# Mask bias on VectorE, inverse roots without GpSimd's power, a third rows buffer and a third mixture sum

### Which function is being tuned?

```python
# layer 0: 16 heads of 128, 8 key heads, a mask over the 128 keys of each block
scores = einsum('bhtd,bhsd->bhts', q, k) / sqrt(128)
attn = softmax(where(mask, scores, -inf))            # rows without any key give 0
# layer 3 attention: 16 heads of 16; q and k are normalised in each head
def _ln(t, w, b):                                    # mean over the 16 channels of a head
    return (t - m) * rsqrt(v + 1e-6) * w + b
q, k, k_dca = _ln(x @ Wq + bq), _ln(y_main @ Wk + bk), _ln(kv_dca[:, :, 0])
ctx = _attn(q, k, v) + _attn(q, k_dca, v_dca)        # 112 main keys, 16 others
# layer 3 feed-forward: 64 experts, 8 for each token, at most 128 rows an expert
topw, topi = top_k(softmax(x @ router_weight.T), 8)
h = silu(xe @ Wg[e]) * (xe @ Wu[e])                  # 256 -> 96
y[token] += topw * (h @ down_proj[e])                # 96 -> 256
```

### What was edited?

Four edits. The first attention's bias is built on all partitions and added to the scores in PSUM by VectorE, and the matmul with ones is gone. In the last attention the inverse root is exp(-0.5 ln v) on ScalarE, followed by one Newton step on VectorE. The buffers of routed rows (RB) and the mixture sums (AC) are three instead of two; the expert loop has 12 row buffers instead of 8 (XR), and the weights come two experts at a time instead of four (QE). The sum buffers in DRAM are also blanked at the start and read back at the end, so both grow by one.

```diff
@@ first attention, TensorE
-                else:
-                    mm(B5, ones_b[:], mask_bias[:, tok(S.of(i))], True, False)
-                    last = mm(B5[:, b * P:(b + 1) * P], q_sb[:, i % 2, b * P:(b + 1) * P], keys, A.rms, True)
+                    last = mm(B5[:, b * P:(b + 1) * P], q_sb[:, i % 2, b * P:(b + 1) * P], keys)
@@ first attention, VectorE
                 done(dve, A.s_mm, s, h)
+                if not A.rms:
+                    link(nc.vector.tensor_tensor(B5, B5, mask_bias[:, tok(S.of(h))], ALU.add))
                 link(nc.vector.tensor_reduce(mx[:, i, :], B5.rearrange("p (b k) -> p b k", b=TB), AX.X, ALU.max))
@@ start, VectorE
-        nc.vector.tensor_scalar(mask_bias[0:1, :], mask_row[0:1, :], 1.0, NEG_BIG, ALU.subtract, ALU.mult).then_inc(mask_ready, 1)
+        nc.vector.tensor_scalar(mask_bias, mask_all, 1.0, NEG_BIG, ALU.subtract, ALU.mult).then_inc(mask_ready, 1)
@@ last attention, ScalarE
+        b = due(t, VAR_AT, 4, B)
+        if b is not None:
+            done(act, l3_var_ready, b, 0)
+            nc.scalar.activation(l3_t[:, 2 + b % 2, :], l3_var[:, b % 2, :], ACT.Ln).then_inc(l3_ln_ready.sem, 1)
+            done(act, l3_ln_ready, b, 0)
+            done(act, l3_n_ready, b - 2, 0)
+            nc.scalar.activation(l3_r[:, b % 2, :], l3_t[:, 2 + b % 2, :], ACT.Exp, scale=-0.5).then_inc(l3_r_ready.sem, 1)
@@ last attention, VectorE
             done(dve, l3_r_ready, b, 0)
+            v, r, t1, t2 = l3_var[:, b % 2, :], l3_r[:, b % 2, :], l3_t[:, 0, :], l3_t[:, 1, :]
+            link = Chain(dve, l3_var_chain, b, 1)
+            link(nc.vector.tensor_tensor(t1, r, r, ALU.mult))
+            link(nc.vector.scalar_tensor_tensor(t2, t1, -0.5, v, ALU.mult, ALU.mult))
+            link(nc.vector.scalar_tensor_tensor(r, t2, 1.5, r, ALU.add, ALU.mult))
@@ rows of a pair, VectorE (the same in the routing, and in the indirect DMAs)
-            if g >= 2:
-                done(dve, rows_written[g % 2], g // 2, -1)
+            if g >= RB:
+                done(dve, rows_written[g % RB], g // RB, -1)
@@ last attention, GpSimd
-            b = due(t, VAR_AT, 4, B)
-            if b is not None:
-                done(pool, l3_var_ready, b, 0)
-                done(pool, l3_n_ready, b - 2, 0)
-                nc.gpsimd.tensor_tensor(out=l3_r[:, b % 2, :], in0=l3_var[:, b % 2, :], in1=neg_half[:, 0:32], op=ALU.pow)\
-                    .then_inc(l3_r_ready.sem, 1)
@@ sizes
-    XR = 8
+    XR = 12
-    QE = 4
+    QE = 2
+    RB = 3
+    AC = 3
@@ expert loop, GpSimd (the waits of SyncE and VectorE on earlier additions change alike)
-            done(pool, f3_added[e % 2], 0, 16 * (e // 2) - 1)
-            nc.gpsimd.indirect_dma_start(acc[e % 2], ...
+            if e >= AC:
+                done(pool, f3_added[e % AC], 0, 16 * (e // AC) - 1)
+            nc.gpsimd.indirect_dma_start(acc[e % AC], ...
@@ end, VectorE
-            nc.vector.tensor_tensor(f3_sum[0][:, b], f3_sum[0][:, b], f3_sum[1][:, b], ALU.add).then_inc(sum_chain, 1)
-            dve.wait_ge(sum_chain, j + 1)
+            for i in range(1, AC):
+                nc.vector.tensor_tensor(f3_sum[0][:, b], f3_sum[0][:, b], f3_sum[i][:, b], ALU.add).then_inc(sum_chain, 1)
+                dve.wait_ge(sum_chain, j * (AC - 1) + i)
```

### Where does the old version spend its time?

The page is one execution under the profiler, slowest core; times in us unless marked ns, Lnnn a source line. Parts: engine busy times, 40 slices in busy tenths (PEclk is TensorE's granted clock), DMA queues, the critical chain, the costliest instruction groups (busy, mean ns, idle before and its releaser), DMA issues.

```text
span 2663.4 us, 37680 instructions
## 1 busy us (share of the span) xinstructions
PE 2210.3 (83%) x11482; PEld 1545.2 (58%) x11513; DVE 1232.2 (46%) x3409; ACT 1150.0 (43%) x3509; POOL 1057.8 (40%) x899
## 2 busy tenths in 40 slices
PE   5999999789999969869999998889985878734663
PEld 4666667657667636546666565456653656523553
DVE  2433433466766653355555553433344565531212
ACT  3444444245545533346655554323332665511111
POOL 1211111033344344534445453125563357655443
PEclk8999999899999989989999999999995999866777
DMA  9999000200000034510000001436654012104877
GB/s 353 357 351 335 11 1 1 64 1 1 1 18 18 5 95 83 114 62 1 1 1 24 11 34 57 119 100 102 103 100 125 9 49 70 55 9 97 173 156 170
DMA packets 213905, 228.85 MB, mean 86 GB/s; under 512 B 30860, under 2 KB 205604, under 8 KB 212942
## 3 DMA queue, kind: packets, MB, share of 16 engines
q1 hardware_dynamic: 176462, 178.30, 22.3%
q0 software_dynamic: 37248, 48.14, 10.0%
HBM read 93.26 MB, written 141.62 MB: 88 GB/s over the span
## 4 chain that ended last, share of the span: by engine, by line
PE 25%; issue 9%; DMA 8%; POOL 7%; DVE 6%; ACT 2%; SPq 1%; POOLq 0%; DVEq 0%; ACTq 0%
PE ps L130 20%; DMA moe_sum<-work 5%; POOL f_rows L2783 4%; POOL weights L2630 2%; DMA work<-f_rows 1%; PE ps L554 1%; PE ps L582 1%; PE ps L1871 1%; PE ps L1886 1%; POOL rk L439 1%; DMA f_rows<-ctx,weights 1%; ACT work L639 1%; PE ps L408 1%; PE ps L1636 0%; DVE mx L689 0%
## 5 line engine op out<-in xcount | busy, mean ns | idle before, releaser
L130 PE MATMUL ps<-weights,work 128*128 128x126 f32 (+7 forms) x3328 | 705.1, 346 | 26.6 <-ACT weights L2474 12.8
L130 PEld LDWEIGHTS ps<-weights,work 128*128 128x128 f32 (+2 forms) x3328 | 476.6, 196 | 81.1 <-issue 26.0
L130 PE MATMUL ps<-work,weights 128*128 128x512 f32 (+3 forms) x1456 | 504.6, 475 | 2.7 <-ACT work L648 2.7
L130 PE MATMUL ps<-xn_T,weights 128*128 128x512 f32 (+5 forms) x1056 | 382.2, 497 | 13.1 <-DVE weights L1148 6.7
L130 PEld LDWEIGHTS ps<-work,weights 128*128 128x128 f32 (+2 forms) x1456 | 234.8, 196 | 89.9 <-issue 75.3
L1949 POOL DMA_INDIRECT f_sum<-work x120 | 184.9, 1541 | 193.2 <-ACT work L1910 172.2
L724 POOL TENSOR_TENSOR work<-work,rinv 128x512 f32<-128x512 f32 x128 | 133.3, 1041 | 305.3 <-DVE rinv L674 282.1
L130 PEld LDWEIGHTS ps<-xn_T,weights 128*128 128x128 f32 (+3 forms) x1056 | 167.0, 190 | 114.5 <-issue 97.0
L1020 POOL TENSOR_TENSOR work<-weights,head_sel 128x512 f32<-128x512 f32 x128 | 134.3, 1053 | 228.1 <-PE ps L130 200.2
L970 ACT ACTIVATE work<-ps,n_negm 128x128 f32<-128x128 f32 x512 | 145.2, 370 | 133.9 <-DVE n_negm L997 130.4
L639 ACT ACTIVATE work<-ps,negm,rq 128x128 f32<-128x128 f32 x256 | 113.7, 454 | 148.5 <-DVE negm L692 148.5
(11 more groups left out here) (317 smaller groups left out, 3507.3 us busy)
## 6 DMA issues: line engine op xcount, KB each, us to landing
f_rows<-weights SPq DMA_DIRECT2D x25, 2176.0 KB, 19.5
work<-f_rows SPq DMA_DIRECT2D x120, 136.0 KB, 2.5
weights<-in_L_ffn_gate_up_proj SPq DMA_DIRECT2D x16, 768.0 KB, 6.4
f_rows<-weights SPq DMA_DIRECT2D x4, 2592.0 KB, 24.4
work<-f_rows SPq DMA_DIRECT2D x64, 162.0 KB, 2.7
f_sum<-weights SPq DMA_DIRECT2D x4, 2176.0 KB, 16.3
weights<-in_L_ffn_W SPq DMA_DIRECT2D x96, 88.0 KB
weights<-in_L_ffn_down_proj SPq DMA_DIRECT2D x16, 384.0 KB, 8.2
```

Of the source, the lines that this page charges most:

```text
L130: return nc.tensor.matmul(out, lhsT, rhs, start=start, stop=stop, skip_group_check=True)
```

### How long did it take before?

| what | value |
|---|---|
| measured, median of 3 | 2668.92 us |
| the profiled execution's own time | 2665.14 us |
| its span | 2663.4 us |
| TensorE busy | 2210.3 us, 83% |
| VectorE, ScalarE, GpSimd busy | 1232.2, 1150.0, 1057.8 us |
| mean granted TensorE clock | 0.918 of full speed |
| 120 to 470 us (first attention) | TensorE busy 345.36 of 350, VectorE 133.45, ScalarE 164.67; clock 1.00 |
| 2200 to 2300 us (last attention, routing) | TensorE busy 80.31 of 100, GpSimd 69.04, ScalarE 58.53; clock 0.93 |
| row writes in the routing | one indirect DMA of GpSimd every 1.28 us (starts at 2389.91, 2391.18, 2392.46 us) |
| expert loop | from about 2424 to 2642 us |
| chain that ended last, over the whole span | additions to the sums (moe_sum) 5.3%, row writes of L2783 3.6%, power of L2630 1.9% |

### What was predicted before the run?

Bounds taken: TensorE in the first attention, GpSimd's power and row-write waits in the last, two additions in flight in the expert loop. 2669 - 14 - 35 - 26 + 5 = 2599, rounded to 2600 us, range 2568 to 2640.

### Did it help?

New time over old: 0.9645, so faster.

The changed kernel takes 2571.54 us, the median of four runs (2568.93 to 2579.99), against 2669.66 us of the kernel before in the same four rounds. The ratio is 0.9645, with a 95% interval of 0.9615 to 0.9675. Its profiled span is 2567.2 us, 96.2 us shorter than before.

A forecast was written before the change was run, and what follows sets the result against it.

The forecast's parts named there:

- the faster root: Last attention: replacing GpSimd's 5.43 us power saves 1.5 us for each of eight powers before the routing pairs.
- First attention: First attention: TensorE sets the pace, the mask matmul goes, VectorE's addition stays inside the step; at most 24 us, 14 taken.
- Last attention: Last attention with routing: power replaced, third rows buffer removes VectorE's wait; a pair goes from 41.5 to about 35 us; 35 us gained.
- Expert loop: Expert loop: three additions in flight instead of two, 3.4 us an expert becomes 3.0 us; 26 us gained.
- DMA's floor: Expert loop: DMA already busy 0.77 of the time, so an expert takes no less than 2.6 us.
- End: End of the kernel: reading and adding a third sum, 2 MB more, costs 5 us.
- The way to the other side: First attention 19 us longer, last attention 1 us a step slower, additions slowed, end 5 us: about 2700 us; slower 0.04.

### Why the forecast of the sum held, and which of its steps did not

The forecast was 2600 us with a range of 2568 to 2640; the measured 2571.54 us lies 3.5 us above its lower end. The direction was right, the gain of 98 us was forecast as 69, and two of its steps fell: the effect of the faster root in the last attention, and an expert loop reckoned from the third sum alone.

**Main cause.** More buffers and finer loads shortened two stages that had waited for DMA. (1) In the last attention VectorE waited 40.5 us for row writes to land before it could refill one of two buffers. With three buffers it never waits, and the routing takes 195.5 us instead of 239.1. The changed kernel with only this buffer taken back took 2606.95 us, with 41.2 us of the same wait. (2) The expert loop went from 217.2 to 159.5 us. The changed kernel with only the third sum taken back took 2593.56 us, with a loop of 190.8 us; with 8 row buffers and weights four at a time it took 2597.79 us, with a loop of 185.4 us. TensorE's waits for reads of rows fell from 118.8 us in 26 waits to 40.6 us in one. The waits for earlier additions, of GpSimd and VectorE together, fell from 75.0 to 57.9 us.

**First attention: right in kind, a little large.** The step was that TensorE sets the pace, that the mask matmul's time falls out and that VectorE's addition hides: 14 us. TensorE stays 100% busy, and most steps went from 5.87 to 5.66 us, the 0.21 us that each mask matmul took of its queue. From the first to the last normalisation the stage is 10.0 us shorter and not 64 x 0.21 = 13.4 us. The first four steps, with no other work to cover it, show the addition: they took 17.9 us instead of 15.9, and TensorE waits 1.64 us there for the exponential instead of 0.97. The table load behind the stage moves 8.4 us in the two profiled runs. That figure is less sure, since the first normalisation starts anywhere from 73.2 to 76.2 us in kernels with the same code up to there.

**Last attention: the sum nearly right by luck, the reason wrong.** The step was that GpSimd's power of 5.43 us stands in the chain: 1.5 us for each of eight powers ahead of the routing, and together with the third buffer 6 us for each of four pairs. These give 12 + 24 = 36 us, already above the 35 us that the forecast entered with something added for the end. Ahead of the routing the change cost 6.5 us instead. Pairs there already came every 33.5 and 34.2 us before (rstd at 2115.26, 2148.72 and 2182.89 us) and TensorE was busy 60.08 of 68 us. The power was hidden behind it, though the chain of waits named it: with the power put back the pairs there take 33.5 and 34.1 us. In its place came 32 table loads of 1.28 us on ScalarE in the whole stage, which the forecast had priced at nothing; ScalarE is busy 66.83 of the first 98 us against 50.13 of 93 before. That the loads, and not the three small VectorE operations, make up the cost is likely but was not separated. In the routing the gain was 43.7 us, and nearly all of it is the third buffer's. With the power put back and three buffers kept, the routing took 199.4 us, 39.7 us less than before, a pair 34.4 us, and the kernel 2569.9 us; without the power and with two buffers a pair took 40.5 to 40.9 us. Four pairs became 7.4 to 8.4 us shorter, the next one 6.2 us. With three buffers the writes of one pair may run over into the next, so GpSimd, busy 85.78 of 104 us with the power put back, holds no one up for long. Forecast 35 us, measured 43.7 - 6.5 = 37.2 us: the two halves were off by 18.5 and some 20 us in opposite directions.

The Trainium skill, page "ScalarE: Activation LUTs", section "Table sets: the hidden batching unit", states that a logarithm followed by an exponential needs one load, as one set has both. This trace does not agree: two loads in each block. The Trainium skill, same page, section "What ACT_TABLE_LOAD costs", gives about 1283 ns for the load, and the trace agrees. The same section of the Trainium skill adds a drain of about 1380 ns for each switch to a different set; here the whole gap from the square's end at 2023.90 to the logarithm's start at 2025.21 us is 1.31 us, so the trace does not show that drain.

**Expert loop: the term that was mis-sized.** The step was 26 us: two additions in flight become three, the pace goes from 3.4 to 3.0 us an expert, and DMA's floor is 2.6 us. The measured gain is 57.7 us. For the third sum alone the step was nearly right: the kernel with three sums and the old row buffers and weight loads has a loop of 185.4 us, 31.8 us shorter than before, at 2.9 us an expert. What failed is that the 12 row buffers and the finer weight loads stood in the sum at nothing, without a reason; taking both back costs 25.9 us, of which roughly 11.5 us go to the buffers and 14.4 us to the loads. The forecast's reading of two additions as a pair of 8.13 and 3.95 us is two rounds of two: from 2552.04 to 2566.18 us four additions went out, 3.5 us each. Its floor was about right. Over the whole loop before, DMA was busy 0.72 of 219 us, that is 158 us, or 2.5 us an expert; the loop after takes 161 us with DMA busy 0.92, and 0.99 while weights stream. So the loop came down to about that estimate, which is no strict bound: with the same loop code and two buffers of routed rows it took 154.9 us. Why the finer weight loads help was not traced.

**End: right in kind.** 5 us were forecast for reading and adding a third sum; the time from the last addition to the end grew by 8.0 us.

**The way to the other side** was a longer chain of scores, maximum and exponential in every step of the first attention, ScalarE held up by VectorE's variances, and additions that slow each other. It did not occur: the first attention's chain showed mainly in its first four steps, by 2.0 us, and the expert loop got faster. The last attention did get slower ahead of the routing, by 6.5 us, but not by ScalarE waiting for variances: its idle time before the logarithms and their table loads is about 1 us in all (0.3 us for each kind of table load, 0.2 us for each of the two operations).

**What stays open.** Between identical code in the middle of the program, profiled runs differ from 1563.4 to 1574.7 us. So effects of a few us, as the mask's and the root's on the whole time, are read from their stages and not from the totals. Why this program loads a table between logarithm and exponential stays open, and what the new root would do with one table for both wasn't tried. Nor was a fifth output buffer in the expert loop, where VectorE's 53.4 us of waiting for additions is what remains of that wait.

### What carries over to other kernels?

Where an engine waits for a transfer to land before it refills a buffer, count what one more buffer frees before making the transfer's issuer faster. Here the buffer gave some 40 us in its stage; the faster root gave 4 us there, cost 6 us ahead of it, and changed the whole time by nothing that the runs resolve. A chain of waits that names an operation doesn't price its removal; compare the stage's period with the busiest engine's first. For a loop that is fed and drained by DMA, mean DMA share times the loop's length is a rough estimate of how short it can get (158 us here, 154.9 to 159.5 reached). Every size that a change touches in such a loop needs a term of its own, not only the one that the chain names.

### What did the runs show of the hardware that was not expected?

- Logarithm and exponential in turn on ScalarE reload the table each time in this program: 32 loads of 1283 ns, for 32 operations of 229 ns each.
- The loop's edits add up within the 5 us spread of a loop: 31.3 us for the third sum and 25.9 us for the other two sizes against 57.7 us together, while the loop's DMA time (share times length) stays at 147 to 158 us.
- An addition takes longer to land in the denser loop, median 4.1 us before and 5.6 us after, and the loop still gets shorter. With the third sum taken back it is 4.9 us, with the other two sizes taken back 4.4 us, so more of the rise comes with the row reads and weight loads than with the third sum.
- TensorE's granted clock in the loop went from 0.78 of full speed, with TensorE busy 134 of 219 us, to 0.85, busy 120 of 161 us. Its busy share does not settle it: with 8 row buffers the clock was 0.92 at 116 of 171 us.
